# Forming the next image's scaled weights inside the column transforms, and four places for a chunk's result

**Trace summary.** One profiled execution on the slowest core, in us unless ns is written; L12 is line 12 of the kernel. 1 busy time (PEld: TensorE's weight loads), 2 busy tenths in 40 slices (PEclk: granted clock), 3 DMA queues, 4 the chain that ended last, 5 costly groups with the idle time before them and its releaser, 6 DMA issues. The chain is left out here.

```text
span 8150.2 us, 131006 instructions
## 1 busy us (share of the span) xinstructions
PE 7303.8 (90%) x47606; PEld 4417.0 (54%) x47606; DVE 6970.8 (86%) x6662; ACT 3479.7 (43%) x5666; POOL 504.4 (6%) x894
## 2 busy tenths in 40 slices
PE   5888999999999999999999999999988883878897
PEld 3555555555555555555555555555644442445554
DVE  6998999999999989999998999899727887745454
ACT  2444444444444444444444444444336562221111
POOL 0000000000000000000000000000001221001111
PEclk9999999999999999999999999999999996989998
DMA  4111232222232222222222322122266763549998
GB/s 111 56 53 52 82 90 87 73 78 90 63 94 82 90 70 86 83 79 85 78 86 66 99 76 81 58 72 72 74 188 184 185 166 80 149 125 316 317 325 304
DMA packets 476736, 938.92 MB, mean 115 GB/s; under 512 B 89181, under 2 KB 257550, under 8 KB 458382
## 3 DMA queue, kind: packets, MB, share of 16 engines
q1 hardware_dynamic: 406158, 674.72, 27.7%
q0 software_dynamic: 68480, 256.17, 10.3%
q10 hardware_dynamic: 1536, 0.53, 0.0%
HBM read 586.87 MB, written 277.09 MB: 106 GB/s over the span
## 5 line engine op out<-in xcount | busy, mean ns | idle before, releaser
L781 DVE SCALAR_TENSOR_TENSOR dwo<-y,wdw,dwo 128x1016 f32<-128x1016 f32 (+1 forms) x4096 | 4904.9, 1275 | 95.0 <-ACT dwo L574 95.0
L312 PE MATMUL py<-xA,wqA 128*128 128x512 f32 (+1 forms) x2720 | 1285.5, 595 | 66.9 <-ACT yn L602 27.2
L367 PEld LDWEIGHTS pV<-band,yv 128*128 128x128 f32 x9216 | 1206.0, 191 | 184.5 <-issue 134.0
L367 PE MATMUL pV<-band,yv 128*128 128x192 f32 (+2 forms) x9216 | 1239.8, 294 | 29.2 <-ACT vT L606 27.1
L564 ACT ACTIVATE y<-py 128x512 f32<-128x512 f32 (+1 forms) x1088 | 565.2, 570 | 1037.3 <-PE py L318 1037.1
L318 PE MATMUL py<-xB,wqB 64*128 64x512 f32 (+2 forms) x2720 | 761.8, 622 | 0.0
L312 PEld LDWEIGHTS py<-xA,wqA 128*128 128x128 f32 x2720 | 467.8, 194 | 501.4 <-issue 398.2
L340 PE MATMUL pS<-dwo 64*128 64x128 f32 x8192 | 580.4, 296 | 167.4 <-DVE dwo L781 167.4
L656 ACT ACTIVATE sq<-dwo 128x1024 f32<-128x1024 f32 x512 | 540.1, 1055 | 359.9 <-DVE dwo L781 186.2
L340 PEld LDWEIGHTS pS<-dwo 64*128 64x128 f32 x8192 | 531.9, 205 | 293.8 <-DVE dwo L781 256.5
L574 ACT ACTIVATE dwo<-y,wdw 128x1024 f32<-128x1024 f32 x512 | 558.9, 1145 | 0.0
(11 more groups left out here) (212 smaller groups left out, 7560.4 us busy)
## 6 DMA issues: line engine op xcount, KB each, us to landing
rA<-x_in SPq DMA_DIRECT2D x138, 512.0 KB, 4.4
x<-rA SPq DMA_DIRECT2D x128, 512.0 KB, 2.9
fxA<-x SPq DMA_DIRECT2D x128, 512.0 KB, 4.1
pxA<-x SPq DMA_DIRECT2D x64, 1024.0 KB, 10.1
out<-pxA POOLq DMA_DIRECT2D x64, 1024.0 KB, 9.1
yv<-yn SPq DMA_DIRECT2D x2016, 32.0 KB, 1.9
xA<-x_in SPq DMA_DIRECT2D x112, 512.0 KB, 3.9
sA<-x_in POOLq DMA_DIRECT2D x112, 512.0 KB, 3.9
```

The source lines that it names most:

```text
L312: pe.matmul(py[m][:, 0:k * W], wqA[:, t * 128:t * 128 + 128], xA[s][:, (r0 - first) * W:(r0 - first + k) * W], start=True, stop=False)
L367: mm = pe.matmul(pV[:, at:at + part.stop - part.start], block[:, dw:dw + W], band[:, n, dw, part], start=(c == 0 and dw == 0 and part.stop ...
L781: dve.scalar_tensor_tensor(out=out, in0=y[:, t, dh:dh + R, lo + dw - 1:hi + dw - 1], scalar=wdw[:, t, 3 * dh + dw:3 * dh + dw + 1], in1=ou ...
```

**Old kernel.**

| | before |
|---|---|
| median of 3 runs | 8146.35 us (8145.45 to 8161.42) |
| the profiled execution's own time | 8151.74 us |
| its span in the profile | 8150.2 us |
| TensorE (PE) busy in the span | 7303.8 us, 90% |
| VectorE (DVE) busy | 6970.8 us, 86% |
| ScalarE (ACT) busy | 3479.7 us, 43% |
| mean granted TensorE clock, of full speed | 0.955 |

**Computes.**

```python
x = x + _L0_conv_ref(_gn(x), ...)          # layer 0
x = x + _L1_conv_ref(_gn(x), ...)          # layer 1: x is (8, 192, 128, 128)

def _forward(x, conv1_w, ...):
    x1 = _c1x1(x, conv1_w)                  # 192 -> 48 channels
    x_0, x_05, x_1 = (x1[:, :C0], x1[:, C0:C1 - C0], x1[:, C1 - C0:C1])
    Fre = _frft2d(x_05.astype(C64), angle)
    mag, pha = (jnp.abs(Fre), jnp.angle(Fre))
    ...
    fre = jnp.fft.rfft2(x_1)
    fm, fp = (jnp.abs(fre), jnp.angle(fre))
    ...
    x_0o = _c1x1(x_0, conv_0_w, conv_0_b)
```

**Patch.** Two things are changed in the forward stage. The weights of image b + 1 are scaled by ScalarE between its copies 2 and 3 of image b's 16 column results, TensorE multiplies for the shift behind its fourth column piece, and ScalarE copies the shift behind its sixth; the first image's are formed ahead of the loop. So that the pipeline knows the next image, the last full pass is written out behind the loop. And `s`, from which a chunk is turned and stored, gets four places with four semaphores in place of two, so a move to it waits for the store and the turn of four chunks earlier and not of two.

```diff
-    body(0, None, None)
+    body(0, None, None, 1 if B > 1 else None)
     if B > 1:
-        body(1, 0, None)
+        body(1, 0, None, 2 if B > 2 else None)
+    if B > 3:
+        with eng.Fori(2, B - 1) as b:
+            body(b, b - 1, b - 2, b + 1)
     if B > 2:
-        with eng.Fori(2, B) as b:
-            body(b, b - 1, b - 2)
-    body(None, B - 1, B - 2 if B > 1 else None)
-    body(None, None, B - 1)
+        body(B - 1, B - 2, B - 3, None)
+    body(None, B - 1, B - 2 if B > 1 else None, None)
+    body(None, None, B - 1, None)
...
     xA, xB = sb("fxA", [CA, XS, PX]), sb("fxB", [2 * CB, XS, PX // 2])
-    s = sb("f_s", [128, 2, 2, 256])
+    s = sb("f_s", [128, XS, 2, 256])
     xT = sb("xT", [128, 2 * FC, H])
...
     w_done, w_moved = sem("f_w_done"), sem("f_w_moved")
-    s_out = [sem("s_out0"), sem("s_out1")]
+    s_out = [sem(f"s_out{n}") for n in range(XS)]
     f_done, f_moved = sem("f_done"), sem("f_moved")
...
                     dst = pick(cat0, b)[:, R * i:R * i + R, :].rearrange("c (h r g) w -> c h r g w", h=2, r=2)[:, :, :, g, :]
-                    sp.dma_start(dst, s[64 * g:64 * g + FC, i % 2, :, :].rearrange("c h (r w) -> c h r w", r=2)).then_inc(
-                        s_out[i % 2], 16)
+                    sp.dma_start(dst, s[64 * g:64 * g + FC, i % XS, :, :].rearrange("c h (r w) -> c h r w", r=2)).then_inc(
+                        s_out[i % XS], 16)
...
                 store_x0(B - 1, i)
-            for n in range(2):
-                sp.wait_ge(s_out[n], 32 * B * (NCH // 2))
+            for n in range(XS):
+                sp.wait_ge(s_out[n], 32 * B * (NCH // XS))
...
-            def body(b, turned, old):
+            def body(b, turned, old, nxt):
                 if old is not None:
...
                 for q in range(4):
-                    mm = pe.transpose(pT[:, q * 128:(q + 1) * 128], s[:, i % 2, q // 2, (q % 2) * W:(q % 2 + 1) * W], eye[:])
+                    mm = pe.transpose(pT[:, q * 128:(q + 1) * 128], s[:, i % XS, q // 2, (q % 2) * W:(q % 2 + 1) * W], eye[:])
                 mm.then_inc(row_done, 1)
...
-            def columns(b):
+            def columns(b, nxt):
...
                         n += 1
+                        if n == 4 and nxt is not None:
+                            shift(nxt)
...
-            def body(b, turned, old):
-                if b is not None:
-                    shift(b)
+            def body(b, turned, old, nxt):
                 for i in range(NCH):
...
                     turn(b, NCH - 1)
-                    columns(b)
+                    columns(b, nxt)
...
             pe.wait_ge(w_moved, 2)
+            shift(0)
             lagged(pe, B, body)
...
-                at_least(act, s_out[i % 2], 32 * (b * (NCH // 2) + i // 2))
-                at_least(act, row_done, g - 1)
-                act.activation(s[:, i % 2], pX[i % 2][:, :, 0:256], ACT.Identity, bias=fb[:, 0:1]).then_inc(x_moved, 1)
+                at_least(act, s_out[i % XS], 32 * (b * (NCH // XS) + i // XS))
+                at_least(act, row_done, g + 1 - XS)
+                act.activation(s[:, i % XS], pX[i % 2][:, :, 0:256], ACT.Identity, bias=fb[:, 0:1]).then_inc(x_moved, 1)
...
-            def move_columns(b):
+            def move_columns(b, nxt):
...
                         n += 1
+                        if n == 2 and nxt is not None:
+                            scale_weights(nxt)
+                        if n == 6 and nxt is not None:
+                            take_offset(nxt)
...
-            def body(b, turned, old):
-                if b is not None:
-                    scale_weights(b)
-                    take_offset(b)
+            def body(b, turned, old, nxt):
                 for i in range(NCH):
...
                     move_turned(b, NCH - 1)
-                    move_columns(b)
+                    move_columns(b, nxt)
                 if turned is not None:
...
+            scale_weights(0)
+            take_offset(0)
             lagged(act, B, body)
...
-            def body(b, turned, old):
+            def body(b, turned, old, nxt):
                 if old is not None:
...
                     phase(old, 0)
```

**Effect.** Change in run time: -0.75%.

| | before | after |
|---|---|---|
| median time | 8145.9 us (8143.54 to 8161.42, 4 runs) | 8085.14 us (8081.28 to 8090.72, 4 runs) |
| ratio after / before | | 0.9925, 95% interval 0.9912 to 0.9938 |
| span of the profiled execution | 8150.2 us | 8084.6 us |

The time falls by 0.75%, about 61 us, inside the predicted range and lower than the predicted 8098 us.

The account below looks back on a forecast made before the run. VectorE was taken to bound the forward stage: terms of 38 - 7 + 20 + 15 = 66 us were capped at 48 us (87 to 80 us an image, seven times), giving 8098 us, range 8074 to 8130.

Parts of the forecast that it names:

- The waits decide, not the busy engines: Forward stage: TensorE busy about 73 us and VectorE about 72 of an 86.8 us image, neither saturated, so waits set the time.
- The wait at the head, 5.5 us an image, goes away: Head of each image: TensorE's wait for scaled weights vanishes at the 7 heads with an image before them, 38 us.
- About 1 us an image is given back among the column transforms: Column copies, where ScalarE and TensorE alternate: four small ScalarE instructions moved there cost about 1 us an image, 7 us.
- The four places: Chunk results: fewer ScalarE store waits save TensorE 20 us of turned-copy waits and 15 us of late loads over eight images.
- VectorE caps an image at about 80 us: Forward stage: VectorE needs about 72 + 8 = 80 us an image, limiting the gain to 87 to 80, seven times, 48 us.
- The strongest way to a slower end: Earlier loads and stores collide on DMA; load waits triple, 5.6 to 17 us an image, giving 8190 us; slower had chance 0.03.
- the sum before the cap, 66 us: Forward stage: head, give-back, turned copies and loads together, 38 - 7 + 20 + 15 = 66 us, before VectorE's limit.

**Why the prediction was right, and where its steps were wrong.**

The time fell by 0.75%, about 61 us, where 48 us had been forecast. The main cause is the move of the next image's scaled weights and shift out of the image's head, where TensorE waited 5.5 us for them and then ran its next matmuls at the lower clock. With that move alone, and two places for a chunk's result as before, the kernel took 0.9940 of the time before (0.9928 to 0.9952), and an image of the forward stage 82.6 us in place of 91.7 us; with both parts it is 0.9925 and 81.5 us. With the four places alone it is 0.9982 (0.9973 to 0.9991) and 87.6 us. (Images are measured over the five from the third to the eighth, in which all three steps of the pipeline are at work.)

- **The waits decide, not the busy engines: right for most of the gain.** TensorE was idle for 83.7 of 458.3 us in five images, and 36.9 of the 50.8 us gained are idle time. The rest is busy time, which the prediction left as it was.
- **The wait at the head, 5.5 us an image, goes away: right, but the term was mis-sized.** The 27.4 us of five images went to nothing. The prediction left out what follows the wait: the granted clock was 1.00 ahead of it and 0.50 behind it, so that the first matmuls of chunk 0 took 1.98 us where they take 1.08 us after the change. The move alone lowered TensorE's busy time in five images from 374.7 to 359.7 us and raised the clock from 0.91 to 0.96. Some 3 us an image were thus missing from the sum: about 2 of them stand at the head itself, 1.6 in chunk 0 and 0.4 in the shift's matmuls, and where in the image the rest arose is not traced. An image gained 9.1 us from the move, not 5.5 less 1. In time, 38 - 7 = 31 us had been counted for the move, and alone it took 0.6%, about 49 us, off. The page "TensorE: Matmul & The Clock Gate" of the Trainium skill (Part 1: The HAM clock gate) says that the clock's gate follows how busy TensorE has been recently; the 1.00, 0.81, 0.50, 0.76 and 1.00 around this wait agree.
- **About 1 us an image is given back among the column transforms: right.** With the shift among them they take 13.3 us from the first matmul to the last, and took 12.4 us without it. The shift's own matmuls end 0.8 us after they start, at full clock, where they took 1.2 us behind the wait.
- **The four places: one term right, one wrong.** TensorE's waits for ScalarE's copies of the turned chunks fell from 20.3 to 7.1 us in five images, about 21 us over eight, as counted. Its waits for the pixel loads were to fall by 15 us over eight images; in five images they came to 30.4 us before, 27.8 us with the four places alone and 33.5 us with both parts. With the stores of magnitude and angle cut to a sixteenth there were none at all. Before the change each of the ten waits for loads in five images begins 7.6 to 9.6 us after the start of a burst of eight of those stores. So these bursts cause the waits, and no place for a chunk's result takes them away. In time, the places alone took 0.2%, about 15 us, off, where 20 + 15 had been counted. The page "DMA: Bandwidth & Descriptors" of the Trainium skill (Queues, rings and completion order) says that each DMA engine takes turns between the queues that have work for it, packet by packet; loads that come late behind the bursts of another queue are in line with it, and no run here shows the turns themselves.
- **VectorE caps an image at about 80 us: wrong.** The step set 72 us of work and 8 us of arctangent waits, taken as fixed, against a mean of 87 us over seven images. From the first chunk's move of the first image to that of the eighth that mean is now (6573.56 - 6027.1) / 7 = 78.1 us, below the cap. It holds the first two images, in which VectorE had 0 and 48 us of work; in the five full ones it was busy for 75 us of 91.7. And the waits were not fixed: they fell from 67.6 to 19.6 us in five images, 13.5 to 3.9 us each. The move alone brought them to 22.6 us, 9 us less an image and not 5.5, which fits the 8.3 us by which the stretch from the column transforms to chunk 1 became shorter, as the arctangent stands behind chunk 1. With one of VectorE's long operations made cheap, 60.4 us less work in five images, an image took 80.4 us in place of 81.5. The waits were slack of VectorE behind the other engines. With the stores of magnitude and angle cut to a sixteenth an image took 78.2 us, with VectorE busy for 94% of it; whether VectorE is the limit there is not shown.
- **The strongest way to a slower end did not happen.** TensorE's waits for loads were to triple; they grew by a tenth, although the DMA share rose from 0.69 to 0.80.

So the forecast came near the time partly by luck, with errors that cancel: the sum before the cap, 66 us, lacked the clock and counted a gain in the loads that never came, and the cap took 18 us off it that the runs do not show. The gains of the two parts do not add up either. An image gains 9.1 and 4.1 us from each alone, and 10.2 us from both. Why they do not is open: from the move alone to both parts the waits for loads rise from 27.4 to 33.5 us, but with VectorE's work cut they are 26.9 us in a still shorter image, so that a faster image need not bring longer ones.

**What to carry to other kernels.**

A short wait of TensorE costs more than its length where the clock falls in it: read the granted clock in the stretch behind the wait, and add the slow matmuls to what its removal is worth. Waits of an engine for results that another makes from its data are not part of its work: before calling it the cap, ask whether they would shrink with the rest of the loop, and test it by making that engine's work shorter. Take a cap and the time that it is set against from the same images, and not from a mean over images that fill the pipeline. A wait for a load can be caused by another queue's stores: see whether the waits begin at a fixed time behind a burst of stores, and whether they go when the stores are made small. The median time to landing alone does not show it, as it also rose from 4.1 to 5.4 us with the four places alone, with load waits no longer than before.

**What the runs showed of the hardware that was not expected.**

Over a wait of 5.5 us TensorE's granted clock went from 1.00 to 0.50, and the stretch behind it ran at 0.50 for 3.2 us and at 0.76 for 3.1 us more. The changed kernel shows the same behind a load wait of 4.7 us: 1.00 ahead of it, 0.50 for the 3.1 us behind it. Bursts of stores on GpSimd's queue (about 1 MB of magnitude or angle in eight DMAs for a first field) made loads on SyncE's queue late: with four places for a chunk's result, the pieces of 128 KB landed in a median of 5.9 us with these stores and 3.8 us with stores of a sixteenth. With two places and the full stores it was 4.5 us.
